# A GRU recurrence on one core: fp32 products of weights and state in place of three bf16 passes

## The edit

The three gates are computed with one fp32 product for each pair of a 128-row chunk of the state and a group of 128 columns, 16 a gate, from the fp32 weights and the fp32 state. The splits of weights and state, their tiles and the passes are gone, and the tile of the seeds, which took the place of the fp32 weights, has a place of its own. For n, only two of four slots a group are used in the scan: the transposition writes its output in an order that puts them side by side, and the scan runs over 64 elements a partition instead of 128. The biases come as extra rows of the seeds' tile, filled once, instead of products of their own. The first four quarters are split on ScalarE and VectorE instead of GpSimd, with five banks for the input's products at the start instead of two.

```diff
-        whi = sb("whi", [P, KC, NG * D], BF16)
-        wlo = sb("wlo", [P, KC, NG * D], BF16)
-        gseed = whh[:].rearrange("p k n -> p (k n)").bitcast(BF16)
+        gseed = sb("gseed", [P, 2 * TC * QW], BF16)
...
-        dr = sb("dr", [P, KC * B, 4])
+        dr = sb("dr", [P, KC, B, 2])
-        t2 = sb("t2", [P, KC * B, 4])
-        hx = sb("hx", [P, 2 + (2 * KC - 1) * B * 4])
+        t2 = sb("t2", [P, KC, B, 2])
+        hx = sb("hx", [P, KC, B, 2])
...
-        R, NB, ZB, G = bank[0], bank[1], bank[2], bank[3:5]
+        R, NB, ZB, G = bank[0], bank[1], bank[2], bank[3:8]
...
+        h_state = hx[:, :, :, 1]
+        n_pairs = nT[:].rearrange("p k (i two) -> p two (k i)", two=2)[:, 0, :]
+        n_turned = nT[:].rearrange("p k (b s) -> p k s b", s=4)
...
-                def recur(into, done, gate, passes, t):
-
-                    for a, (part, h, needs_lo) in enumerate(passes):
-                        if needs_lo:
-                            pe.wait_ge(lo_ready, t + 1)
-                        for k in range(KC):
-                            hk = h[k] if isinstance(h, list) else h[:, k, :]
-                            rows = B if h is h_hi else 32
-                            for j in range(KC):
-                                at = gate * D + j * P
-                                last = nc.tensor.matmul(into[32 * j:32 * j + rows, 0:P], hk, part[:, k, at:at + P],
-                                                        start=False, stop=(a + 1 == len(passes) and k == KC - 1))
+                def recur(into, done, gate):
+                    for k in range(KC):
+                        for j in range(KC):
+                            at = gate * D + j * P
+                            last = nc.tensor.matmul(into[32 * j:32 * j + B, 0:P], h_state[:, k, :], whh[:, k, at:at + P],
+                                                    start=False, stop=(k == KC - 1))
                     last.then_inc(done, 1)
 
                 def step(i, s, at, slot):
                     t = i * QS + s
-                    pe.wait_ge(hi_ready, t + 1)
-                    recur(R, r_done, 0, [(whi, h_hi, False), (wlo, h_hi, False), (whi, h_lo_wide, True)], t)
-                    recur(NB, n_done, 2, [(wlo, h_all, False), (whi, h_all, False)], t)
-                    recur(ZB, z_done, 1, [(whi, h_hi, False), (wlo, h_hi, False), (whi, h_lo_wide, False)], t)
+                    pe.wait_ge(h_ready, t + 1)
+                    recur(R, r_done, 0)
+                    recur(NB, n_done, 2)
+                    if s == 0:
+                        pe.wait_ge(xc_ready, i + 1)
+                        pe.wait_ge(q_kept, i + AHEAD)
                     if s == QS - 1:
                         pe.wait_ge(seeds_ld[0], (i + KC) // 2 * 48 + 48)
                         pe.wait_ge(seeds_ld[1], (i + KC + 1) // 2 * 48)
+                    recur(ZB, z_done, 1)
                     pe.wait_ge(rT_done, t + 1)
                     seed(R, 0, pick, at)
                     pe.wait_ge(nT_done, t + 1)
-                    seed_n(at)
-                    if s == 0:
-                        pe.wait_ge(xc_ready, i + 1)
-                        pe.wait_ge(q_kept, i + AHEAD)
-                        bias_unit(G[0], slot, True)
-                    input_unit(G[0], xc, slot, s, False)
+                    seed(NB, 2, pick_in, at)
+                    input_unit(G[0], xc, slot, s, s == 0)
                     pe.wait_ge(zT_done, t + 1)
                     seed(ZB, 1, pick, at)
...
-                        nc.vector.transpose(nT[:].rearrange("p i s -> p (i s)"), NB[:, 0:P]).then_inc(nT_done, 1)
+                        nc.vector.transpose(n_turned, NB[:, 0:P].rearrange("p (k s b) -> p k s b", s=4, b=B)).then_inc(nT_done, 1)
...
+                        nc.vector.tensor_tensor_scan(t2[:].rearrange(flat), dr[:].rearrange(flat), n_pairs, 0.0, ALU.mult, ALU.add).then_inc(t2_ready, 1)
...
-                        dve.wait_ge(hi_ready, t + 2)
-                        nc.vector.tensor_tensor(h_lo, h_state, h_hi, ALU.subtract
-                                                ).then_inc(lo_ready, 1)
```

More of the change, by code:

```diff
@@ L729, in gru @@
         rest = sb("gate_rest", [P, QW])
-        parts = [sb(f"parts{i}", [P, 3, QW], BF16) for i in range(2)]
+        parts = [sb(f"parts{i}", [P, 3, QW], BF16) for i in range(KC)]
+        rest0 = [sb(f"gate_rest_first{i}", [P, QW]) for i in range(2)]
         pick = sb("pick", [P, KC, 32], BF16)
         pick_in = sb("pick_in", [P, KC, 32], BF16)
[L733 to L741, removed]
+        brow = sb("brow", [2 * KC, QW])
+        bmid = sb("brow_mid", [2 * KC, QW])
+        bpart = sb("bpart", [2 * KC, 4, QW], BF16)
+        of_bias = sb("of_bias", [P, 2, KC])
+        pick_f = sb("pick_f", [P, KC, B])
         one = sb("pick_one", [P, 32])
@@ L749, in gru @@
         rT = sb("rT", [P, KC, 32])
-        nT = sb("nT", [P, KC * B, 4])
+        nT = sb("nT", [P, KC, 32])
         zT = sb("zT", [P, KC, 32])
-        t2 = sb("t2", [P, KC * B, 4])
-        hx = sb("hx", [P, 2 + (2 * KC - 1) * B * 4])
-        ld, ldb, ldc, c_done, b_step, split_hi, split_lo = (
-            sem("ld"), sem("ldb"), sem("ldc"), sem("c_done"), sem("b_step"), sem("split_hi"), sem("split_lo"))
+        t2 = sb("t2", [P, KC, B, 2])
+        hx = sb("hx", [P, KC, B, 2])
+        ld, ldb, ldc, c_done, b_step = sem("ld"), sem("ldb"), sem("ldc"), sem("c_done"), sem("b_step")
+        first_hi, first_rest, first_mid, first_parts, seeds_first, seeds_more = (
+            sem("first_hi"), sem("first_rest"), sem("first_mid"), sem("first_parts"), sem("seeds_first"),
+            sem("seeds_more"))
         q_kept, part_step, parts_ready, seeds_ld = (
@@ L759, in gru @@
         unit_done, xc_step, xc_ready = sem("unit_done"), sem("xc_step"), sem("xc_ready")
-        hi_ready, lo_ready, h_kept = sem("hi_ready"), sem("lo_ready"), sem("h_kept")
+        h_ready, h_kept = sem("h_ready"), sem("h_kept")
         r_done, n_done, z_done = sem("r_done"), sem("n_done"), sem("z_done")
@@ L764, in gru @@
         t2_ready, d_ready, pool_turn, sp_turn = sem("t2_ready"), sem("d_ready"), sem("pool_turn"), sem("sp_turn")
-        R, NB, ZB, G = bank[0], bank[1], bank[2], bank[3:5]
+        R, NB, ZB, G = bank[0], bank[1], bank[2], bank[3:8]
         NCH = T // TC
         NQ = T // QS
[L770 to L778, removed]
+        h_state = hx[:, :, :, 1]
+        n_pairs = nT[:].rearrange("p k (i two) -> p two (k i)", two=2)[:, 0, :]
+        n_turned = nT[:].rearrange("p k (b s) -> p k s b", s=4)
+        flat = "p k b s -> p (k b s)"
         steps_of = xT[:].rearrange("p k (b t) -> p k b t", t=T)
@@ L783, in _ @@
             def _(sp):
[L784 to L789, removed]
+                sp.dma_start(brow[:], io["b_rows"]).then_inc(ldb, 16)
                 sp.dma_start(cond[:], io["condP"].rearrange("(k p) b -> p k b", p=P)).then_inc(ld, 16)
-                sp.dma_start(brow[:], io["b_hn"]).then_inc(ld, 16)
                 sp.wait_ge(b_step, 6)
[L793 to L796, removed]
+                sp.dma_start(gseed[96:P, 0:QW], bpart[:]).then_inc(ldc, 16)
                 for spent in self.spent:
@@ L805, in hand_out @@
                         sp.dma_start(gseed[at:at + B, bass.ds(par * (TC * QW), TC * QW)], parts[i][:, x, :]).then_inc(seeds_ld[i], 16)
-                sp.wait_ge(split_lo, KC)
-                for j in range(AHEAD - 1):
-                    hand_out(j, j % 2, j // KC, j % KC)
+                for j in range(KC):
+                    sp.wait_ge(first_parts, j + 1)
+                    sp.dma_start(gseed[B * j:B * j + B, 0:TC * QW], parts[j][:, 0, :]).then_inc(seeds_first, 16)
+                sp.wait_ge(seeds_first, 16 * KC)
+                sp.wait_ge(seeds_more, 16 * 2 * KC)
+                for i in range(2):
+                    sp.sem_inc(seeds_ld[i], 48 * KC // 2)
+                hand_out(KC, 0, 1, 0)
                 with sp.Fori(0, NCH // 2) as cc:
@@ L822, in _ @@
             def _(pe):
-                def bias_unit(into, slot, first):
-                    nc.tensor.matmul(into[:, 0:QW], onesb[:], bias_row[:, bass.ds(slot * QW, QW)], start=first, stop=False)
                 def input_unit(into, x, slot, k, first):
@@ L832, in seed @@
                                      gseed[:, bass.ds(at + gate * P, P)], start=True, stop=False)
-                def seed_n(at):
-                    seed(NB, 2, pick_in, at)
-                    nc.tensor.matmul(NB[:, 0:P], pick_hn[:].rearrange("p j c -> p (j c)"), bpart[:], start=False, stop=False)
-                def recur(into, done, gate, passes, t):
-                    for a, (part, h, needs_lo) in enumerate(passes):
-                        if needs_lo:
-                            pe.wait_ge(lo_ready, t + 1)
-                        for k in range(KC):
-                            hk = h[k] if isinstance(h, list) else h[:, k, :]
-                            rows = B if h is h_hi else 32
```

(148 more changed lines are left out.)

## The computation

```python
# x: [8, 256, 512], the output of layer 0; cond_2048: [8, 512], the first state
def cell(h, x):
    gi = x @ W_ih + b_ih            # W_ih: [512, 1536]
    gh = h @ W_hh + b_hh            # W_hh: [512, 1536]
    i_r, i_z, i_n = jnp.split(gi, 3, axis=-1)
    h_r, h_z, h_n = jnp.split(gh, 3, axis=-1)
    r = jax.nn.sigmoid(i_r + h_r)
    z = jax.nn.sigmoid(i_z + h_z)
    n = jnp.tanh(i_n + r * h_n)
    h_new = (1.0 - z) * n + z * h
    return (h_new, h_new)
xs = jnp.swapaxes(inputs, 0, 1)
_, hs = jax.lax.scan(cell, initial_state, xs)
```

## Where the time went without the edit

| | before |
|---|---|
| time, median of 3 runs | 2339.52 us (2333.06 to 2351.09) |
| time of the profiled execution | 2336.33 us |
| its span in the trace | 2334.4 us |
| TensorE products, busy | 2068.6 us (89%) |
| TensorE weight loads, busy | 1372.7 us (59%) |
| VectorE, busy | 1342.0 us (57%) |
| ScalarE, busy | 821.5 us (35%) |
| GpSimd, busy | 767.9 us (33%) |
| granted TensorE clock, mean | 0.926 of full speed |

### One profiled run, no edit

One profiled execution on the slowest core, in us unless ns is written; L12 is line 12 of the kernel. 1 busy time (PEld: TensorE's weight loads), 2 busy tenths in 40 slices (PEclk: granted clock), 3 DMA queues, 4 the chain that ended last, 5 costly groups with the idle time before them and its releaser, 6 DMA issues. The chain is left out here.

```text
span 2334.4 us, 99860 instructions
## 1 busy us (share of the span) xinstructions
PE 2068.6 (89%) x42482; PEld 1372.7 (59%) x42501; DVE 1342.0 (57%) x3280; ACT 821.5 (35%) x1691; POOL 767.9 (33%) x995
## 2 busy tenths in 40 slices
PE   3998888988759999999999999979879898889986
PEld 2544444444327777777777777745456566556654
DVE  3345556555546666666666666674535656566563
ACT  1222323213212222222222222233245556666553
POOL 0000000000032333333333333322146766776674
PEclk9799999999869999999999999976579999999997
DMA  6000000001021111111111111131159999999996
GB/s 242 33 1 0 0 0 0 0 0 38 17 27 21 20 25 21 25 23 23 23 22 24 22 24 21 25 111 52 49 162 224 243 221 243 238 234 243 228 238 125
DMA packets 95972, 191.95 MB, mean 82 GB/s; under 512 B 14320, under 2 KB 41352, under 8 KB 95928
## 3 DMA queue, kind: packets, MB, share of 16 engines
q1 hardware_dynamic: 64856, 116.64, 19.8%
q0 software_dynamic: 28672, 71.32, 14.6%
q10 hardware_dynamic: 2400, 3.42, 0.4%
HBM read 127.39 MB, written 43.58 MB: 73 GB/s over the span
## 5 line engine op out<-in xcount | busy, mean ns | idle before, releaser
L848 PE MATMUL bank<-whi,hx 128*8 128x128 bf16 (+1 forms) x20480 | 483.4, 222 | 12.3 <-issue 8.2
L848 PEld LDWEIGHTS bank<-whi,hx 128*8 128x8 bf16 (+1 forms) x20480 | 361.0, 114 | 116.7 <-DVE hx L986 113.7
L848 PE MATMUL bank<-wlo,hx 128*8 128x128 bf16 (+1 forms) x12288 | 308.9, 219 | 0.6 <-issue 0.6
L1619 POOL DMA_INDIRECT out_rows<-y,slot_tok x128 | 236.4, 1847 | 166.9 <-DMA out_rows<-y,slot_tok 77.9
L1660 PE MATMUL bank<-xgT,wgu_hi 128*112 128x256 bf16 (+1 forms) x1536 | 275.1, 281 | 2.2 <-DVE xgT L1779 2.2
L827 PE MATMUL bank<-w_in,xc 128*128 (+1 forms) x528 | 231.7, 522 | 6.2 <-ACT gq L906 6.2
L999 POOL COPY xT<-hx 128x32 f32 x256 | 61.9, 242 | 531.1 <-DVE hx L986 531.1
L848 PEld LDWEIGHTS bank<-wlo,hx 128*8 128x8 bf16 (+1 forms) x12288 | 214.0, 95 | 0.7 <-issue 0.7
L1660 PE MATMUL bank<-xgT,wgu_lo 128*112 128x256 bf16 (+1 forms) x768 | 214.2, 279 | 0.0
L919 ACT ACTIVATE dr<-rT 128x32 f32<-128x32 f32 x256 | 67.8, 265 | 398.1 <-DVE rT L971 398.1
L971 DVE STREAM_TRANSPOSE rT<-bank 128x128 f32<-128x128 f32 x256 | 81.2, 317 | 219.3 <-PE bank L848 219.3
(11 more groups left out here) (286 smaller groups left out, 3886.5 us busy)
## 6 DMA issues: line engine op xcount, KB each, us to landing
wgu<-in_w_gate_up SPq DMA_DIRECT2D x64, 704.0 KB, 4.6
whh<-parts SPq DMA_DIRECT2D x207, 96.0 KB
wdn<-in_w_down SPq DMA_DIRECT2D x64, 224.0 KB, 4.3
wdn<-in_w_down SPq DMA_DIRECT2D x64, 128.0 KB, 5.1
x<-in_x SPq DMA_DIRECT2D x4, 1024.0 KB, 20.9
hs_rows<-rows SPq DMA_DIRECT2D x16, 256.0 KB, 2.3
out_rows<-x SPq DMA_DIRECT2D x16, 256.0 KB, 2.0
w_in<-in_W_qkv SPq DMA_DIRECT2D x1, 3072.0 KB, 26.0
```

Source lines behind the costliest of these rows:

```text
L848: last = nc.tensor.matmul(into[32 * j:32 * j + rows, 0:P], hk, part[:, k, at:at + P], start=False, stop=(a + 1 == len(passes) and k == KC ...
L1619: nc.gpsimd.indirect_dma_start(self.out, bass.IndirectOffsetOnAxis(slot_tok[:, u:u + 1].bitcast(U32), 0), y[e % 2][h][:], None, compute_op ...
```

## A guess before measuring

The prediction took the recurrence's 256 steps, a closed chain through TensorE's products and the turn of z, as the bound. It summed 2340 + 205 - 35 - 20 = 2490 us, range 2440 to 2540.

## On the chip

The edit cost 7.6% of the run time.

The changed kernel took 2518.49 us (median of 4 runs, 2501.16 to 2526.07), the kernel before 2336.29 us (median of 4, 2330.78 to 2351.09). The ratio of their means is 1.0759, with a 95% interval of 1.068 to 1.0837. The profiled execution took 2523.67 us, with a span of 2521.9 us.

What follows compares the result with a forecast made beforehand.

Steps and rivals of the forecast that it cites:

- fp32 as four bf16 passes, 0.89 us a gate: In the recurrence, a gate's sixteen fp32 products of 128 columns take 0.89 us, as much as four bf16 passes.
- Only what lies ahead of the turn of z counts: +0.80 us a step, +205 us in all: In each recurrence step, products before z's turn grow from 1.79 to 2.67 us; the 1.01 us after it hardly changes.
- n's scan and turn lie beside this path: In each recurrence step, n's shorter scan and the state's dropped remainder lie beside the path through z's turn; no size given.
- 35 us back at the quarters, from more slack in TensorE's queue: Mean step, 0.17 us over the plain one from bias products and late TensorE starts at each quarter, gives back 35 us.
- 20 us off the start of the stage, since the weights' split and most of the seeds' handling go: Stage's start, 652.6 to the first turn at 698.5, loses the weights' split and most seeds' handling: -20 us.
- The rival, short fp32 products paced by their records at 14 ns each: Recurrence: 96 records, not columns, set the pace; step about 2.8 us, time some 2210 us; faster by over 1%: 0.08.

## Afterwards

### Why the prediction was right

The main cause of the slowdown: the fp32 products of a step stream as long as twelve bf16 passes, where the kernel before needed eight, and after the change each step waits for the last of them. With the products alone put back to eight bf16 passes and everything else of the change kept, the kernel took 2294.98 us instead of 2518.49; with four bf16 passes for each gate in place of the fp32 products it took 2537.15.

- **fp32 as four bf16 passes, 0.89 us a gate.** The price was read from another stage of the kernel before, where fp32 products in four column groups moved the same number of columns in 0.89 us. Right: the turns of the gates stand 0.87 to 0.88 us apart after the change. (The 1.79 us that it gave to the eight passes before is 8 times 0.224, not 8 times the 0.24 between the two starts that it read; from the first pass to the eighth, 1301.02 to 1302.61, the starts lie 0.227 us apart.) Four bf16 passes in place of the fp32 products gave the same step (3.92 us against 3.89). The Trainium skill's page "FP8 and Floating Point Precision", section "TensorE Precision Notes", says that true FP32 takes four passes through the array, one for each pair of high and low halves. The times here agree with it (2.88 us to the turn of z with fp32, 2.91 with four bf16 passes a gate), though the trace shows two records for a product, not four.
- **Only what lies ahead of the turn of z counts: +0.80 us a step, +205 us in all.** Right: z's turn moved from 2.06 to 2.88 us, the 1.01 us behind it stayed, and the plain step grew by 0.81 to 0.82 us, about 207 us in 256 steps. But the 0.80 doesn't follow from the prediction's own working: by that the turn of z goes from 2.06 to 2.93 us, which is 0.87 us a step, 223 us in 256 steps and a sum of 2508 us instead of 2490. Where the 0.80 comes from isn't said, and that it lies so near the measured 0.82 is luck; both sums lie in the range. The 0.87 was a little high because a gate's products took 0.87 to 0.88 us and not 0.89.
- **n's scan and turn lie beside this path.** The scan became shorter (291 ns instead of 425) and the turn longer (423 ns instead of 317). That they lie beside the path holds for the changed kernel: n's scan ends at 1307.90 and z's turn starts at 1308.04, when z's products are done. In the kernel before, the two paths were level. Over its 256 turns of z VectorE stood idle ahead of them for 3.7 us in all, against 32.2 us after the change: the turn (1303.08) came right behind n's scan, and z's last products ended at about the same time (1302.61 + 0.43 = 1303.04). Longer products put z's path ahead. With fp32 products of half the columns, where the step took 2.80 us, z's turn came behind n's scan. Below, the lines up to L980 are of the kernel before, and L964 is of the changed one; the number behind the second bar is the idle time ahead of all 256 turns, in us.

```profile
1302.61 0.43 PE L848 MATMUL bank<-whi,hx 128*32 128x128 bf16 x16
1302.74 0.42 DVE L976 TENSOR_TENSOR_SCAN t<-dr,nT 128x128 f32<-128x128 f32 x1
...
L980 DVE STREAM_TRANSPOSE zT<-bank 128x128 f32<-128x128 f32 x256 | 80.5, 315 | 3.7 <-PE bank L848 3.7
...
L964 DVE STREAM_TRANSPOSE zT<-bank 128x128 f32<-128x128 f32 x256 | 81.1, 317 | 32.2 <-PE bank L823 0.3
```

- **35 us back at the quarters, from more slack in TensorE's queue.** Nearly right in size: the mean step stood 0.16 us over the plain one before (3.238 over a median of 3.08) and 0.06 after (3.946 over 3.89), some 27 us in 256 steps. The slack that longer products leave was the lesser reason. With bf16 products, hence without that slack, but with the rest of the change, the mean stood only 0.07 us over the plain step. In the kernel before, the first step of a quarter shows what made its surcharge of 0.24 us: TensorE stands 0.19 us, runs the bias product, comes to z's seed late and so starts the next step 1.25 us after the turn of z (1477.60) instead of 1.01. The change took the bias product away and moved the waits beside it; how much each of the two gave isn't shown.

```profile
1477.60 0.31 DVE L980 STREAM_TRANSPOSE zT<-bank 128x128 f32<-128x128 f32 x1
...
1477.83 0.10 PEld L824 LDWEIGHTS bank<-bias_row,onesb_g 128*128 128x128 bf16 x1 [0.19 <-issue]
1477.84 0.34 PE L824 MATMUL bank<-bias_row,onesb_g 128*128 x1
...
1478.70 0.22 PE L831 MATMUL bank<-whh,pick 128*128 x1
...
1478.85 0.23 PEld L848 LDWEIGHTS bank<-whi,hx 128*8 128x8 bf16 x16 [0.37 <-DVE hx L986]
```

- **20 us off the start of the stage, since the weights' split and most of the seeds' handling go.** The term that was mis-sized: it was 10.9 us (45.9 to 35.0). And the split of the weights was not on that path. With the split put back, along with the bf16 products, the start still took 34.5 us (647.5 to 682.0). What holds the first product back is the landing of the first seeds, as the timeline after the change shows: their last transfers are issued by 675.9 us, and TensorE starts at 687.5, released by such a transfer.

```profile
674.70 1.18 POOL L1021 DMA_DIRECT2D gseed<-parts  x2 [0.42 <-DVE parts L942]
...
687.54 0.26 PE L816 MATMUL bank<-gseed,pick 128*128 128x128 bf16 x1 [12.95 <-DMA gseed<-parts]
```

- **The rival, short fp32 products paced by their records at 14 ns each.** It didn't happen: 96 records took 2.52 us, 26 ns each, and with 64 columns instead of 128 the same 96 took 1.34 us. The columns set the pace.

The sum of the measured terms is +207 - 27 - 11 = +169 us; the medians differ by 182. The profiles show a difference of that size outside the recurrence: the experts' stage, whose code is the same, took 615 us before (1719.4 to the end) and 632 us after (1889.8 to the end), with a mean granted clock of 0.98 and 0.90 in a stretch of 260 us in its middle. In the profiles of the three experiments the same stage took 626 to 634 us. Why its time and clock differ was not tried.

Of the 28 us between the forecast of 2490 and the measured 2518, 2 lie in the steps, 8 in the quarters, 9 in the start and 13 in this rest, less 4 for a kernel before that was taken as 2340 and measured 2336.

### What to carry to other kernels

Count TensorE's work in passes, not in instructions: an fp32 product took as long as four bf16 passes here, so in place of three or two it lengthens a chain that waits for it, however much simpler the code becomes. Look for the price in a row of the same kernel with the same packing into column groups, and set it against the wait that ends last in the step. And a change of several parts should be timed in parts: here the biases as seed rows, the shorter scan and the new start, with bf16 products kept (and n without the state's remainder), make the kernel about 2% faster (2294.98 against 2339.82 us) while the whole made it 7.6% slower.

### What the runs showed of the hardware beyond that

- A turn of 128 by 128 elements that writes its output in another order took 423 ns (mean of 256) where the plain one took 317.
- A scan of 64 elements a partition took 291 ns, one of 128 elements 425 ns: 134 ns for 64 more elements. If every element costs the same, that leaves some 157 ns beside them, an estimate from these two.
- The granted clock stayed at 1.00, the 2.4 GHz level, through the recurrence of both kernels, although TensorE's weight loads wait some 0.47 us for the new state at each step after the change.
